# Global attention: head pieces, projection and result alternate through two PSUM banks, in new orders on all engines, and the row of maxima comes by four transfers

**Profile.** One profiled execution on the slowest core, in us unless ns is written; L12 is line 12 of the kernel. 1 busy time (PEld: TensorE's weight loads), 2 busy tenths in 40 slices (PEclk: granted clock), 3 DMA queues, 4 the chain that ended last, 5 costly groups with the idle time before them and its releaser, 6 DMA issues.

```text
span 1192.1 us, 27955 instructions
## 1 busy us (share of the span) xinstructions
PE 1067.6 (90%) x8896; PEld 647.6 (54%) x8896; DVE 899.5 (75%) x1416; ACT 786.2 (66%) x2012; POOL 591.4 (50%) x541
## 2 busy tenths in 40 slices
PE   4799999999999996999999998996899999997995
PEld 3555454555545433666666665433566666666442
DVE  2557677676776547999999985655899999995785
ACT  2455565555655335999999985224899999996344
POOL 4001110111101137899999992115999999993222
PEclk8899999999999878999999999998999999998998
DMA  5000000000000001111111111001111111110001
GB/s 171 1 10 2 10 10 0 9 0 9 9 0 1 1 19 28 32 33 36 26 35 26 35 26 48 1 0 36 28 38 27 35 27 35 30 32 20 0 27 45
DMA packets 34418, 28.62 MB, mean 24 GB/s; under 512 B 13450, under 2 KB 24500, under 8 KB 34356
## 3 DMA queue, kind: packets, MB, share of 16 engines
q1 hardware_dynamic: 34356, 27.84, 9.6%
HBM read 8.82 MB, written 2.10 MB: 9 GB/s over the span
## 4 chain that ended last, share of the span: by engine, by line
PE 54%; issue 17%; DVE 15%; POOL 7%; ACT 4%; DMA 1%; DVEq 1%; POOLq 1%; SPq 0%; ACTq 0%
PE ps_a L371 6%; PE ps_b L1176 6%; PE ps_b L1324 5%; PE ps_a L392 5%; PE ps_a L395 4%; PE ps_a L382 4%; PE ps_b L1333 3%; PE ps_b L1246 3%; DVE b_ss L1511 3%; PE ps_a L358 3%; PE ps_b L1230 3%; PE ps_b L1271 3%; DVE a_nmax L688 3%; POOL b_qk L1111 3%; PE ps_a L349 2%
## 5 line engine op out<-in xcount | busy, mean ns | idle before, releaser
L1420 ACT ACTIVATE b_probs<-ps_b,b_bias,b_rn 128x128 f32<-128x128 f32 x512 | 226.7, 464 | 19.6 <-DVE b_bias L1525 19.6
L688 DVE TENSOR_REDUCE a_nmax<-ps_a 128x2 fp32r<-128x1024 f32 x128 | 155.2, 1212 | 108.4 <-PE ps_a L371 106.2
L575 ACT ACTIVATE a_probs<-ps_a 128x512 f32<-128x512 f32 x256 | 145.7, 600 | 121.4 <-PE ps_a L382 119.9
L1092 POOL TENSOR_TENSOR b_rn<-b_rn,b_mhalf 128x16 f32<-128x16 f32 x64 | 187.4, 2928 | 0.7 <-POOL b_rn L1087 0.7
L1537 DVE TENSOR_TENSOR b_probs<-b_probs,b_rden 128x512 f32<-128x512 f32 x128 | 146.1, 1181 | 2.2
L1176 PE MATMUL ps_b<-b_wqkv,b_hT 128*128 128x512 f32 x256 | 128.7, 627 | 5.4 <-DVE b_rs L1506 5.4
L1098 POOL TENSOR_TENSOR b_qk<-b_rc,b_rs 128x512 f32<-128x512 f32 x64 | 81.5, 1274 | 67.4 <-DVE b_rs L1506 66.4
L382 PE MATMUL ps_a<-a_qT,a_kT 97*128 97x512 f32 x256 | 110.1, 479 | 2.2 <-ACT a_probs L575 2.1
L371 PE MATMUL ps_a<-a_kT,a_qT 96*128 96x512 f32 x256 | 101.2, 478 | 10.7 <-DVE a_nmax L688 9.3
L1420 ACT ACTIVATION_READ_ACCUMULATOR b_probs<-ps_b,b_bias,b_rn 128x1 f32 x512 | 107.5, 210 | 0.0
L1104 POOL TENSOR_TENSOR b_qk<-b_rc,b_rs 128x512 f32<-128x512 f32 x64 | 107.1, 1673 | 0.0
(11 more groups left out here) (122 smaller groups left out, 2342.7 us busy)
## 6 DMA issues: line engine op xcount, KB each, us to landing
b_vmix<-b_v SPq DMA_DIRECT2D x128, 128.0 KB, 2.3
a_xstage<-in_x SPq DMA_DIRECT2D x8, 256.0 KB, 2.8
out_x<-xtok SPq DMA_DIRECT2D x8, 256.0 KB, 2.3
b_wqkv<-in_wqkv SPq DMA_DIRECT2D x2, 768.0 KB, 5.8
a_qT<-a_nmax SPq DMA_DIRECT2D x64, 2.0 KB, 1.9
c_w<-in_w SPq DMA_DIRECT2D x2, 341.0 KB
b_xpos<-in_xpos SPq DMA_DIRECT2D x1, 512.0 KB, 7.1
b_wo<-in_lwo SPq DMA_DIRECT2D x2, 256.0 KB, 5.9
```

What stands on the lines that cost most here:

```text
L575: act.activation(probs[:, h // G, h % G, t, :], ps[:, ST_BANK + i % NST, :], ACT.Exp, scale=SM_SCALE).then_inc(exp_ready.sem, 1)
L688: dve.tensor_reduce(nmax[:, h, 2 * half:2 * half + 2], ps[:, S_BANK:S_BANK + 2, :], AX_X, ALU.max, negate=True).then_inc(max_ready.sem, 1)
L1092: pool.tensor_tensor(rn[:, t, :], rn[:, t, :], mhalf[:], ALU.pow).then_inc(rn_link.sem, 1)
L1420: act.activation(probs[:, t % 2, e, :], ps[:, S_BANK + r, a * P:(a + 1) * P], ACT.Exp, scale=rn[:, t, h:h + 1], bias=bias[:, t % 2, e:e + ...
```

**Starting point.**

- time, median of 3 runs: 1192.46 us (1189.04 to 1193.66)
- time of the profiled execution: 1193.87 us
- its span: 1192.1 us
- TensorE matmul busy (PE): 1067.6 us, 90% of the span
- VectorE busy (DVE): 899.5 us, 75%
- ScalarE busy (ACT): 786.2 us, 66%
- GpSimd busy (POOL): 591.4 us, 50%
- mean granted TensorE clock: 0.967

**Reference program.**

```python
qg = hidden_states @ Wq
q, gate = (qg[..., :H * D], qg[..., H * D:])
k = hidden_states @ Wk
v = hidden_states @ Wv
...
q = _apply_partial_rope(q, cos, sin)
k = _apply_partial_rope(k, cos, sin)
qg4 = q.reshape(B, KV, G, S, D)
scores = jnp.einsum('bkgsd,bktd->bkgst', qg4, k) / jnp.sqrt(jnp.asarray(D, q.dtype))
attn = jax.nn.softmax(scores, axis=-1)
out = jnp.einsum('bkgst,bktd->bkgsd', attn, v)
out = out.transpose(...).reshape(B, S, H * D)
out = out * jax.nn.silu(gate)
return out @ Wo
...
x = _layernorm(x + _L0_attn_ref(x, L0_attn_Wq, ...), axis=-1)
```

**Modification.** Head pieces, the projection and the turned result now share banks 4 and 7 in turn (`USES`, `BANK_OF`), and each waits for the read of the use before it in its own bank (`head_bank`). Turn 5 of the head goes from the end of one batch's order to the start of the next. The queries of a score tile are 128 neighbouring columns, where before they were every fourth column; so the row of maxima comes by four transfers of 512 bytes, two behind each half of the maxima, where before one of 2 KB came behind both. TensorE, ScalarE, VectorE and GpSimd each get a new order.

```diff
@@ -126,13 +126,21 @@
     ps = memory.enter_context(nc.psum_tensor("ps_a", [P, 8, 512], F32))
     S_BANK, ST_BANK, HEAD_BANK, O_BANK, DEN_BANK, TAIL_BANK = 0, 2, 4, 5, 6, 7
     NST = 2
+    HEAD_BANKS = HEAD_BANK, TAIL_BANK
     FIRST_BANKS = [HEAD_BANK, 0, 1, 2, 3]
     NH = H + KV
 
 
-    HEAD = [("xT", 0)] + [("qkv", t) for t in range(TT)] + [("gate", 0)]
-    HEAD += [("turn", H + g) for g in range(KV)] + [("turn", h) for h in range(3)]
-    HEAD += [("gate", 1)] + [("turn", h) for h in range(3, H)]
+    HEAD = [("xT", 0), ("qkv", 0), ("qkv", 1), ("qkv", 2), ("qkv", 3), ("gate", 0), ("turn", H), ("turn", H + 1), ("turn", 0),
+            ("turn", 1), ("turn", 2), ("gate", 1), ("turn", 3), ("turn", 4), ("turn", 5), ("turn", 6), ("turn", 7)]
+    OWN = [("turn", 5), ("turn", 6), ("turn", 7)]
+
+
+
+    USES = [("turn", 5), ("turn", 6), ("turn", 7), ("xT", 0), ("qkv", 0), ("qkv", 1), ("qkv", 2), ("qkv", 3), ("gate", 0),
+            ("turn", H), ("turn", H + 1), ("turn", 0), ("turn", 1), ("turn", 2), "projected", ("gate", 1), ("turn", 3),
+            "normed", ("turn", 4)]
+    BANK_OF = {use: HEAD_BANKS[k % 2] for k, use in enumerate(USES)}
     NP = len(HEAD)
     PIECE = {piece: k for k, piece in enumerate(HEAD)}
     FIRST_TURN = PIECE["turn", H]
...
@@ -226,13 +234,14 @@
         def max_rows(n):
 
             for h in range(H):
-                sp.wait_ge(mrow_in.sem, mrow_in.at(n, h))
+                sp.wait_ge(mrow_in.sem, mrow_in.at(n, h * TT))
                 sp.sem_inc(passed, 1)
                 sp.wait_ge(st_done.sem, st_done.past(n, (h + 1) * TT))
                 sp.sem_inc(passed, 1)
-                sp.wait_ge(max_ready.sem, max_ready.at(n, 2 * h + 2))
-                sp.dma_start(qT[SPLIT:SPLIT + 1, h, :].bitcast(F32).rearrange("o (p t) -> o p t", t=TT),
-                             nmax[:, h:h + 1, :].bitcast(F32)).then_inc(mrow_in.sem, 16)
+                for t in range(TT):
+                    sp.wait_ge(max_ready.sem, max_ready.at(n, 2 * h + t // 2 + 1))
+                    sp.dma_start(qT[SPLIT:SPLIT + 1, h, t * P:(t + 1) * P].bitcast(F32).rearrange("o (p e) -> o p e", e=1),
+                                 nmax[:, h:h + 1, t:t + 1].bitcast(F32)).then_inc(mrow_in.sem, 16)
 
         with sp.Fori(0, B - 1) as m:
             sp.wait_ge(head_done.sem, head_done.at(m, 1))
@@ -289,20 +298,20 @@
             pool.tensor_tensor(rstd[:, 1, :], rstd[:, 0, :], mhalf[:], ALU.pow).then_inc(rstd_link.sem, 1)
 
         def batch(n, p, cur, nxt, prev):
+            if prev:
+                gated(n - 1, 0)
+            if nxt:
+                duplicate_k(n + 1)
             if cur:
                 keep_v(n, p, 0)
             if nxt:
                 duplicate_q(n + 1)
             if prev:
-                gated(n - 1, 0)
-            if nxt:
-                duplicate_k(n + 1)
+                gated(n - 1, 1)
             if prev:
-                gated(n - 1, 1)
+                deviation(n - 1)
             if cur:
                 keep_v(n, p, 1)
-            if prev:
-                deviation(n - 1)
 
         def head(n, p):
             duplicate_q(n)
@@ -326,18 +335,29 @@
         pe.wait_ge(consts_in, CONSTS)
         pe.wait_ge(consts_set, SETS)
 
-        def piece(n, p, name, banks=(HEAD_BANK,)):
+        def piece_read(n, name):
+            pe.wait_ge(head_read.sem, head_read.at(n, PIECE[name] + 1))
+            if name[0] == "gate":
+                pe.wait_ge(gate_ready.sem, gate_ready.at(n, name[1] + 1))
+
+        def head_bank(n, use, nxt):
+
+            same = [(x, ago) for ago in (1, 0) for x in USES if BANK_OF[x] == BANK_OF[use]]
+            front, ago = [(x, ago) for x, ago in same[:same.index((use, 0))]
+                          if nxt or ago or x in OWN or x in ("projected", "normed")][-1]
+            m = n - ago
+            if front in ("projected", "normed"):
+                if not (isinstance(m, int) and m < 0):
+                    result = norm_link.at(m - 1, 1) if front == "projected" else xs_ready.at(m - 1, 2)
+                    pe.wait_ge((norm_link if front == "projected" else xs_ready).sem, result)
+            else:
+                piece_read(m if front in OWN else m + 1, front)
+            return BANK_OF[use]
+
+        def piece(n, p, name, number):
             kind, i = name
             k = PIECE[name]
-            bank = ps[:, banks[k % len(banks)], :]
-            last_one = k - len(banks)
-
-            if last_one >= 0:
-                pe.wait_ge(head_read.sem, head_read.at(n, last_one + 1))
-                if HEAD[last_one][0] == "gate":
-                    pe.wait_ge(gate_ready.sem, gate_ready.at(n, HEAD[last_one][1] + 1))
-            elif k == 0:
-                pe.wait_ge(head_read.sem, head_read.past(n, NP))
+            bank = ps[:, number, :]
             if kind == "xT":
 
...
@@ -367,7 +387,7 @@
             if half == 0:
                 pe.wait_ge(head_read.sem, head_read.at(n, PIECE["turn", h] + 1))
             for t in range(2):
-                queries = qT[0:SPLIT, h, :].rearrange("d (p t) -> d t p", t=TT)[:, 2 * half + t]
+                queries = qT[0:SPLIT, h, (2 * half + t) * P:(2 * half + t + 1) * P]
                 last = pe.matmul(ps[:, S_BANK + t, :], queries, kT[p][0:SPLIT, h // G, :],
                                  start=True, stop=True)
             last.then_inc(s_done.sem, 1)
@@ -375,7 +395,7 @@
         def scores_t(n, p, h, *tiles):
 
             if tiles[0] == 0:
-                pe.wait_ge(mrow_in.sem, mrow_in.at(n, h + 1))
+                pe.wait_ge(mrow_in.sem, mrow_in.at(n, (h + 1) * TT))
             for t in tiles:
                 i = h * TT + t
...
@@ -430,90 +449,97 @@
 
             def own(*name):
                 if cur:
-                    piece(n, p, name)
+                    piece(n, p, name, head_bank(n, name, nxt))
 
             def following(*name):
                 if nxt:
-                    piece(n + 1, 1 - p, name)
+                    piece(n + 1, 1 - p, name, head_bank(n, name, nxt))
 
             S(0, 0)
             W(0, 3, back=1)
+            S(0, 1)
             T(6, 3, back=1)
-            S(0, 1)
+            own("turn", 5)
+            own("turn", 6)
             T(7, 0, 1, back=1)
-            own("turn", 6)
 
             S(1, 0)
-            T(7, 2, 3, back=1)
+            T(7, 2, back=1)
             own("turn", 7)
+            T(7, 3, back=1)
             following("xT", 0)
             S(1, 1)
+            W(1, 0, back=1)
             T(0, 0)
+
+            S(2, 0)
+            T(0, 1, 2)
             following("qkv", 0)
-            T(0, 1, 2)
-
-            S(2, 0)
             following("qkv", 1)
-            W(1, 0, back=1)
+            S(2, 1)
+            following("qkv", 2)
+            following("qkv", 3)
             T(0, 3)
-            S(2, 1)
+            T(1, 0)
+
+            S(3, 0)
+            T(1, 1)
             W(1, 1, back=1)
-            following("qkv", 2)
-            T(1, 0, 1)
-
-            S(3, 0)
-            following("qkv", 3)
+            T(1, 2)
+            S(3, 1)
+            T(1, 3)
             W(1, 2, back=1)
+
+            S(4, 0)
+            T(2, 0, 1)
             following("gate", 0)
-            S(3, 1)
-            T(1, 2, 3)
+            T(2, 2)
+            S(4, 1)
+            T(2, 3)
             W(1, 3, back=1)
-            T(2, 0, 1)
-
-            S(4, 0)
-            T(2, 2, 3)
+            T(3, 0, 1)
+
+            S(5, 0)
+            T(3, 2)
             following("turn", H)
-            S(4, 1)
             following("turn", H + 1)
-            T(3, 0, 1)
+            T(3, 3)
+            S(5, 1)
+            T(4, 0, 1)
+            W(0, 0)
+
+            S(6, 0)
+            T(4, 2, 3)
             following("turn", 0)
-            T(3, 2, 3)
-
-            S(5, 0)
-            W(0, 0)
-            S(5, 1)
-            T(4, 0)
             following("turn", 1)
             W(0, 1)
-            T(4, 1, 2)
-
-            S(6, 0)
             following("turn", 2)
-            if prev:
-                out_project(n - 1)
-            T(4, 3)
             T(5, 0)
             S(6, 1)
+            if prev:
+                out_project(n - 1, head_bank(n, "projected", nxt))
+
+            S(7, 0)
+            T(5, 1)
             following("gate", 1)
-            T(5, 1)
+            T(5, 2, 3)
+            following("turn", 3)
             W(0, 2)
-
-            S(7, 0)
-            following("turn", 3)
-            T(5, 2, 3)
+            S(7, 1)
+            T(6, 0, 1)
+            if prev:
+                turn_result(n - 1, head_bank(n, "normed", nxt))
             following("turn", 4)
-            if prev:
-                turn_result(n - 1)
-            S(7, 1)
-            T(6, 0)
-            following("turn", 5)
...
@@ -602,58 +627,57 @@
                 if prev:
                     keep(n - 1, g, outs, O_BANK)
 
+            outs_of(0)
             E(6, 3, back=1)
-            dens_of(0)
```

(139 more changed lines are left out.)

2 lines of the change are left out of this document (1 added, 1 removed).

**Effect.** New time over old: 0.9718, so faster.

The kernel takes 1158.73 us (median of 4 runs, 1156.62 to 1160.87) against 1192.18 us for the kernel before beside it; the ratio is 0.9718, 95% interval 0.969 to 0.9746. The span of the profiled execution fell from 1192.1 to 1155.5 us, by 36.6 us.

The account below looks back on a forecast made before the run. TensorE was taken to bound the global attention, leaving at most about 10 us a batch to gain. Gains of 2 to 3, 0.5 and 0.5 us less 0.7 gave about 3 a batch, 24 over eight: 1168 us, 80% range 1148 to 1194.

Parts of the forecast that it names:

- The second bank: Global attention: two alternating banks close most of four waits a batch, each at least 0.63 us, for 2 to 3 us.
- The contiguous queries: Score matmuls: query weight load falls from 315 to 192 ns, mostly hidden; 0.03 us for each of 16 pairs, 0.5 us a batch.
- The four transfers: Row of maxima: four transfers replace one of 2 KB; expected hidden behind 4 us or more of TensorE work.
- The way to the slower side: Transfers queue, transposed scores wait about 0.4 us for each of 64 heads, orders' gain lost: about 1218 us; slower 0.16.
- VectorE's spread: VectorE's rotate and split spread over three gaps between maxima, saving some 0.5 us more a batch.
- new collisions: Two reciprocals and a gate product in one block, normalisation just ahead of its turn: take back about 0.7 us.
- Net 3 us a batch: Global attention: sum of the gains less the collisions, about 3 us a batch, 24 us over eight.

**Why the prediction was right on the time and wrong in two steps.**

**The main cause.** Of the 3.75 us that a steady batch gained (49.48 to 45.73 us), 2.84 us came from the new orders of the engines running over two alternating banks, as one set. With the new layout, the old orders and two banks a batch took 48.57 us; with the new orders as well, 45.73. Neither half does it alone: the second bank under the old orders moved a batch only from 48.66 to 48.57 us, and the new orders on one head bank, with two of ScalarE's reads moved forward to suit it, took 54.03 us. The set belongs together across engines as well: with VectorE's old order in the kernel after, a batch took 65.04 us. About half of the 2.84 us is idle time of TensorE (12.9 us over five batches with two banks and the old orders, 5.9 in the kernel after), and the other half time that the profile counts as busy (229.9 against 222.8 us), at a granted clock of 1.00 in both. Most of the busy part lies in pieces that the new orders put side by side: the q, k and v products took 2.0 us a batch where they took 2.4, the turned heads 4.2 where they took 4.9. Why pieces take less time side by side, and what each engine's order is worth, no run shows.

**The second bank, expected to close four waits of 0.63 us or more for 2 to 3 us a batch: this step failed.** The 0.63 us is the length of ScalarE's read in the chain of waits, and TensorE worked through most of it. At the place that the prediction names, the read starts at 220.34 us and the next turn at 220.97, but TensorE ran transposed scores into the read and stood for only 0.27 us:

```profile
219.98 0.72 PE L382 MATMUL ps_a<-a_qT,a_kT 97*128 97x512 f32 x2
...
220.97 0.64 PE L358 MATMUL ps_a<-ident_sb,a_q 128*96 128x128 f32 x4 [0.27 <-ACT a_qT L565]
```

In the kernel before, the matmuls stood for the bank three times a batch, 1.3 us together, where four times 0.63 give 2.5. With a second bank these waits went (6.5 us of TensorE idle over five batches, now 0), but with the old orders they came back elsewhere: 3.7 us at the q, k and v product, which then waited for ScalarE's copy of the turned input, 1.9 us more for row maxima, 1.3 us for exponentials. TensorE's waits over five batches came to 12.0 us with one bank and 12.2 us with two. The idle time falls only where the order puts enough other work between a piece and what needs its copy: these waits took 4.8 us in the kernel after against 11.4 before. The bank and the orders together did bring 2.93 us a batch (48.66 to 45.73), as much as the step said, but about half of it without any wait that TensorE's idle time shows.

**The contiguous queries, put at 0.5 us a batch: right in kind, but sized a third or more too small.** Put back alone in the kernel after, the old layout cost 0.75 us a batch; put alone into the kernel before, the new one gained 0.82 us. The load takes 189 ns where it took 315. It shows at the score pairs whose first load starts together with their matmuls and not ahead of them: such pairs mostly read 0.85 or 0.86 us before and 0.71 to 0.74 after, while pairs with the load ahead read about 0.63 in both. This also sinks the reading that the layout was the main cause because the pairs' share of the chain fell from 18.5% to 12.1%. The Trainium skill (SBUF — State Buffer, section "Door 1: The DMA port swizzle") says that SBUF works in lines of 16 bytes and that each access which crosses to a new line pays; every fourth column of 4 bytes is one line each, and the trace agrees that such a load is slower, 315 against 189 ns. The same note puts at 4 fp32 how far one can stride for free; a stride of four such columns wasn't free here, and the measurement decides.

**The four transfers, expected to stay hidden: right.** With the old queries, one transfer and four gave 46.48 us a batch alike, and 1166.72 against 1165.56 us. VectorE's waits for the transfers rose, from 1.8 us over the whole kernel before to 12.5 in the kernel after, without a cost in time that the comparison shows. The way to the slower side, turned scores that wait about 0.4 us for each of 64 heads, didn't happen: their weight loads waited for the transfers four times in the whole kernel after, 2.8 us together.

**VectorE's spread (a gain of 0.5 us) and new collisions (a loss of 0.7 us): not measured as such.** They can't be separated by this set of runs, as the order of VectorE doesn't work apart from TensorE's. Of the two collisions named, the normalised result cost nothing in TensorE's own idle time; what the block of reciprocals and gate product cost isn't shown, but the weight loads of the scores waited for row maxima 17.3 us over five batches against 10.2 before. The wait that did appear in the matmuls, 0.75 us a batch for the denominators' copy ahead of a weighting, had not been named.

**Net 3 us a batch, 24 us over eight, 1168 us: the total fits in part by luck, and the sum stopped too early.** The kernel took 1158.73 us, inside the range of 1148 to 1194 us but 9 us below the forecast. A steady batch gained 3.75 us, near the 3 forecast, though the wait behind the largest term was misread and the layout undersized. All that lies ahead of the seventh projection gained 28.1 us (6.47, 18.75 and 2.87). In the first 6.47 us the clock may have a part, as it was granted at 0.82 from 25 to 50 us and 0.93 from 50 to 75 before, and at 0.93 and 1.00 after; no run separates this. The stretch over the end of the attention gained 7.64 us more, and the sum had no term for it. Part of that stretch is a shift, since the projection stands later in the new order. But from the last weighting of the first four heads to the projection both kernels run the same instructions, and took 29.60 us before (420.87 to 450.47) and 25.13 after (389.61 to 414.74). Before, the clock that TensorE was granted fell to 0.50 there, the lower level, 1.2 GHz, and matmuls took about twice as long. The kernel before (start, duration):

```profile
420.87 1.94 PE L392 MATMUL ps_a<-a_probs,a_v 128*32 128x512 f32 x8
...
428.00 3.63 PE L1176 MATMUL ps_b<-b_wqkv,b_hT 128*128 128x512 f32 x4
```

The kernel after:

```profile
389.61 1.07 PE L412 MATMUL ps_a<-a_probs,a_v 128*32 128x512 f32 x8
...
394.79 1.95 PE L1199 MATMUL ps_b<-b_wqkv,b_hT 128*128 128x512 f32 x4
```

The third number from the end is the granted clock over 5 us, first in the kernel before, then in the kernel after:

```profile
419.85:424.85 5.00, 4.71 (x18) 1.29 (x19) 0.97 (x2) 2.37 (x5) 0.57 (x2) 0.50 0.02 0
...
391.76:396.76 5.00, 3.90 (x10) 1.72 (x10) 3.62 (x3) 3.74 (x8) 0.64 (x2) 1.00 0.02 0
```

So about 4.5 us of the gain goes with the clock that stayed up. That goes with the orders, in the one profiled execution of each kernel: the stretch from the seventh projection to the eighth took 32.91 to 32.98 us, at full clock, in the kernel after and in the three others with new orders (old layout with one transfer, with four, and one head bank), and 38.64 and 38.65 us, the clock down to 0.66 on the way, in the two with old orders and the new layout; part of that difference is again the shift. What in the orders keeps the clock up was not tried. The Trainium skill (TensorE: Matmul & The Clock Gate, section "What's actually happening") describes a gate with a lower level by default, which activity of TensorE lifts; these runs show the two levels, and the fall behind a stretch in which TensorE was busy 3.63 of 5 us.

**What to carry to other kernels.**

The length of a read in the chain of waits is not what the engine loses by it: look at that engine's own idle time at that place, 0.27 us here where the chain showed 0.63. A wait for a buffer is worth its time only if what follows it is ready: look up which wait ends next behind it, and move work in between, together with the second buffer. Where several engines run fixed orders against each other, change them as one set, and don't judge one engine's order by putting the old one back. An account by stretches (head, steady batch, end) beats one steady batch times the number of batches.

**What the runs showed that was not expected.**

One engine's order out of step cost 19.3 us a batch, five times what the whole change brought: 13.8 us of it idle time of TensorE, 5.5 us longer busy time at a granted clock of 0.89 in place of 1.00. A stationary operand of 128 columns loads in 189 ns where the columns are neighbours and in 315 to 317 ns at every fourth column of 4 bytes. A row of 2 KB inside the chip by four transfers of 128 pieces of 4 bytes landed nearly as soon as by one of 128 pieces of 16 bytes (median 2.0 against 1.9 us each), with no difference in the kernel's time, though the DMA packets of the whole program rose from 34418 to 62066.
